# Delta rule: the last two elimination steps as whole 128x128 products instead of four 32-column slices a cell

## What was changed

The branch on `WHOLE` goes: steps 3 and 4 also take one product a cell, with all 128 columns of `Qd` as weights and the output on all 128 partitions. The moving data, the banks, their shapes and all waits and signals stay. A group's steps 3 and 4 have 16 products each in place of 64.

```diff
     LOWER, UPPER = slice(0, HALF), slice(HALF, P)
-    WHOLE = 3
     EIGHT = CELLS // 2
...
                         for i in range(TPB):
                             t = EIGHT * h + TPB * q + i
-                            if l < WHOLE:
-                                out = units.tile(x)[:, i * wide:(i + 1) * wide]
-                                last = mm(out.rearrange("p (w n) -> p w n", n=NEAR), Qd[:, t, :], LL[:, levels, t, :])
-                                continue
-                            for j in range(NEARS):
-                                out = units.tile(x)[near(j), i * wide:(i + 1) * wide]
-                                last = mm(out.rearrange("p (w n) -> p w n", n=NEAR), Qd[:, t, near(j)],
-                                          LL[:, levels, t, :])
+                            out = units.tile(x)[:, i * wide:(i + 1) * wide]
+                            last = mm(out.rearrange("p (w n) -> p w n", n=NEAR), Qd[:, t, :], LL[:, levels, t, :])
                         last.then_inc(units.written, 1)
```

## The program it belongs to

```python
q = l2norm(silu(conv(x @ Wq))) * DK ** -0.5      # B, T, 16 heads, 128; k alike, v without the norm
g = -exp(A_log) * softplus(x @ Wf1 @ Wf2 + dt_bias)   # decay, one value for 16 features
beta = sigmoid(x @ Wb)

def step(S, inp):
    qt, kt, vt, gt, bt = inp
    S = S * jnp.exp(gt)[..., None]
    err = jnp.einsum('bhk,bhkv->bhv', kt, S)
    delta = bt[..., None] * (vt - err)
    S = S + kt[..., None] * delta[:, :, None, :]
    ot = jnp.einsum('bhk,bhkv->bhv', qt, S)
    return (S, ot)
y = rmsnorm(o * silu(x @ Wg + bg)) * norm_w
x = x + y @ Wo
```

## Baseline

| | |
|---|---|
| time, median of 3 runs | 995.39 us (993.31 to 996.62) |
| profiled execution, its own time | 989.37 us |
| span of its slowest core (core 5) | 987.3 us; 961.9 to 987.3 over the cores |
| TensorE matmul busy | 834.8 us (85%), 9199 instructions |
| TensorE weight load busy | 602.2 us (61%), 9199 instructions |
| VectorE / ScalarE / GpSimd busy | 539.8 / 445.3 / 364.4 us |
| granted TensorE clock, mean of core 5 | 0.908 |

### Profiler output for the unedited kernel

How to read it: one execution, slowest core, us unless ns; L and a number is a source line. 1 busy time by engine, 2 the same in 40 slices (tenths; PEclk the granted TensorE clock), 3 DMA queues, 4 the chain that set the end, 5 groups by cost and what they waited for, 6 DMA issues and landing times. The chain is left out here.

```text
span 987.3 us, 22772 instructions; the slowest of 8 cores (961.9 to 987.3 us)
## 1 busy us (share of the span) xinstructions
PE 834.8 (85%) x9199; PEld 602.2 (61%) x9199; DVE 539.8 (55%) x1207; ACT 445.3 (45%) x1204; POOL 364.4 (37%) x328
## 2 busy tenths in 40 slices
PE   6567898969889688896968799559998999997998
PEld 4235666757567466674957556335565666666787
DVE  5866755679466676667614233368864333334211
ACT  4543564636556347463723322248862433333111
POOL 1549803598045962459702010466300000000122
PEclk9887888989799799999959789779998999997999
DMA  5267800088100761008190042167700044000560
GB/s 136 86 168 189 233 25 1 21 184 233 27 1 23 192 185 45 1 22 207 33 324 3 9 135 71 38 134 133 248 2 0 1 116 158 1 1 1 130 218 24
DMA packets 54599, 92.81 MB, mean 94 GB/s; under 512 B 7712, under 2 KB 24000, under 8 KB 54336
## 3 DMA queue, kind: packets, MB, share of 16 engines
q1 hardware_dynamic: 53840, 90.05, 33.8%
q0 software_dynamic: 384, 1.05, 0.3%
q10 hardware_dynamic: 272, 0.26, 0.1%
HBM read 85.42 MB, written 7.36 MB: 94 GB/s over the span
## 5 line engine op out<-in xcount | busy, mean ns | idle before, releaser
L713 POOL TENSOR_TENSOR KQ<-KT,dec 128x512 f32<-128x512 f32 x100 | 149.1, 1525 | 7.4 <-PE bankQ L1022 7.3
L1022 PE MATMUL bankP<-XT,W 128*128 128x512 f32 x192 | 107.3, 685 | 13.3 <-DVE VT L1397 7.8
L2186 POOL TENSOR_TENSOR e_sg<-e_sg,e_share 128x256 f32<-128x256 f32 x16 | 11.5, 725 | 207.0 <-DMA e_share_rem<-share 179.4
L887 ACT ACTIVATE R<-Rc 32x256 f32<-32x256 f32 x160 | 66.0, 412 | 29.8 <-DVE Rc L1564 27.8
L1022 PE MATMUL bankQ<-KQ 128*32 128x32 f32 (+2 forms) x2432 | 49.9, 214 | 29.9 <-issue 20.2
L769 POOL TENSOR_TENSOR yrs<-yms,mhalf 128x4 f32<-128x4 f32 x16 | 16.2, 1014 | 152.1 <-DVE yms L1418 152.1
L1022 PEld LDWEIGHTS bankQ<-KQ 128*32 128x32 f32 (+1 forms) x2432 | 44.2, 122 | 44.8 <-issue 31.2
L1022 PEld LDWEIGHTS bankP<-XT,W 128*128 128x128 f32 x192 | 36.4, 212 | 49.1 <-issue 28.3
L2831 ACT ACTIVATE c_s<-c_s,c_nmax 128x512 f32<-128x512 f32 x64 | 45.9, 717 | 24.1 <-DVE c_nmax L2909 24.1
L2126 PE MATMUL e_bank_up<-XT_hid,e_gu 128*128 128x256 f32 (+1 forms) x216 | 51.8, 398 | 2.1 <-DVE e_hT L2198 2.1
L2909 DVE CUSTOM_DVE_ANT_0 c_s<-c_bank_s,c_table 128x512 f32<-128x512 f32 x64 | 43.6, 685 | 9.5 <-PE c_bank_s L2743 8.0
(11 more groups left out here) (347 smaller groups left out, 2036.7 us busy)
## 6 DMA issues: line engine op xcount, KB each, us to landing
dec<-decay SPq DMA_DIRECT2D x128, 256.0 KB, 5.3
s_all<-in_L_ffn_all SPq DMA_DIRECT2D x9, 768.0 KB, 13.4
e_gu<-in_L_ffn_gate_up SPq DMA_DIRECT2D x9, 736.0 KB, 10.3
l_W<-in_L_ffn_kv_wT SPq DMA_DIRECT2D x8, 512.0 KB, 10.9
e_dn<-in_L_ffn_down SPq DMA_DIRECT2D x9, 384.0 KB, 10.0
W<-in_L_attn_Wv SPq DMA_DIRECT2D x4, 512.0 KB, 5.5
W<-in_L_attn_Wk SPq DMA_DIRECT2D x4, 512.0 KB, 7.9
W<-in_L_attn_Wq SPq DMA_DIRECT2D x4, 512.0 KB, 9.7
```

Source lines behind the costliest of these rows:

```text
L713: last = nc.gpsimd.tensor_tensor(out[:, v], a[:, v], b[:, v], ALU.mult)
L887: last = nc.scalar.activation(Qd[near(j), eight(h), near(j)], Rc[near(j), eight(h), :], ACT.Copy)
L1022: return nc.tensor.matmul(out, lhsT, rhs, start=first, stop=last)
```

## Measured

Run time went up by 1.2%.

The kernel with whole products in steps 3 and 4 takes 1002.32 us (median of 5 runs, 1000.8 to 1010.43), before 995.39 us. The ratio is 1.0116, 95% interval [1.0075, 1.0157]: slower by 1.2%, about 11.5 us (7.5 to 15.6 us by the interval), about twice the 5.6 us of the forecast. The two medians alone are 6.9 us apart; the text goes by the ratio. The profiled execution took 1002.32 us.

The account below looks back on a forecast made before the run. TensorE's queue was taken as the bound where the change acts: 8 us more for four groups, less 2.5 us for clock and issue, leaves 5.5 us. Predicted 1001 us, range 993 to 1006 us.

Parts of the forecast that it names:

- the pitch: Steps 3 and 4: a bank of full 128x128 products takes 0.89 us, with 64 and 32 columns as with 96.
- the sum of 8 us: Step 3 to join A: 9.5 us afterwards, adding 2.6 and 1.3 us, about 2 us a group over four groups.
- the 2.5 us taken off for clock and issue: Credit against the longer stretch, for fewer TensorE instructions and a better clock together; 5.5 us of loss is left.
- denser work may also keep the clock up: Projection of four instructions: 1.91 us ahead of these steps, 3.78 us after them at the lower level; part of 2.5 us.
- the issue waits: TensorE's queue: 768 of 9199 matmuls and as many weight loads removed may save waits elsewhere; part of 2.5 us.

## Review

### Why the direction came out as forecast and the size was about half of the measured

The forecast was 1001 us, 5.6 us over before: 8 us for a longer stretch from step 3 to join A, less 2.5 us for a better clock and fewer waits for issue. Measured was a ratio of 1.0116 [1.0075, 1.0157], about 11.5 us. All lengths below are means over the cores, summed over the four head groups; "low" is time at the lower of TensorE's two clock levels, and a "stop" is a wait of TensorE for issue of 0.6 us or more.

**The main cause is that whole 128x128 products hold TensorE longer, on the path: +8.3 us a core between step 3 and join A.** A bank of four cells takes 0.89 us with 128 columns of weights, however few columns it moves, against 0.45 us for step 3 and 0.27 us for step 4 in slices of 32 that run side by side. Summed over four groups the stretch went from 31.4 to 39.7 us, although 4.8 us of stops that the slices had in it went away. With two halves of 64 columns, which also run side by side, it is 29.9 us and the kernel is at 0.9937 of before, so it is the single file of full-width products that costs, not fewer instructions or a form other than slices. And the stretch is the path: slices that ScalarE delayed by 19.8 us there cost 25 us in time. Compared with the code moved to one and the same place by small filler products, whole products cost 16.5 us over slices by the medians, 980.61 to 997.09 us (1.0 to 3.9% by the interval of the slices' four runs). In the traces 10.1 us of it lie in this stretch.

**Right: the pitch and the sum of 8 us.** The prediction read from a 96-column bank that 64 and 32 columns would cost the same, and that the stretch would grow by about 2 us to 9.5 us a group; it grew by 2.1 us, to 9.9 us. Both ends were taken 0.3 to 0.5 us too short, for the two groups read on one core had 7.5 us before and the mean of all is 7.85, and the clock can fall before the stretch ends; the two misses cancelled, which was luck.

**Wrong: the 2.5 us taken off for clock and issue.** The step that failed was "denser work may also keep the clock up", by which the projection behind join A, seen at the lower level, was to speed up. After the change that projection ran at the lower level for all or most of its length in all 24 cases (8 cores, three groups), before in 13 of 24; its mean, to the start of the next product, went from 2.74 to 3.57 us, and the time at the lower level from join A to the far products from 14.7 to 26.1 us a core. That stretch grew by 2.3 us, although a stop of 3.1 us in the last group went away. The term had the wrong sign: -2.5 us was put down, and +2.3 us came, or about +5.4 us without that stop. Step 4 does most of it: with step 4 alone as whole products the low time is 21.2 us and 24 of 24 projections are at the lower level, with step 3 alone it is 14.2 us, as before. The prediction had two projections of one core, one at the higher level behind whole products of step 2 and one at the lower level behind slices, and read the difference as one of density. Over all cores the order is the other way: behind slices whose stops had been moved by 64 further small TensorE instructions a group the projection was at the lower level in 2 of 24 cases, behind halves of 64 columns in 17, behind whole products in 24. What decides it behind the slices of the kernel before is not shown: TensorE had waited for 1.4 to 4.5 us of the stretch where the low clock followed, and for 1.2 to 3.9 us where it did not.

**Half right: the issue waits.** The prediction held that fewer instructions may save waits for issue. Stops did go, 34.8 to 24.1 us a core, but 4.8 us of them stood in the stretch itself, where the sum already counted them. Elsewhere the rest gave nothing that can be seen: the unchanged stretches behind it grew (steps 0 to 2 by 2.7 us, the far products, scan and pairs by 1.3 us). When small filler products in the kernel with whole products brought the stops of one such stretch back (2.9 to 8.5 us), the time stayed the same, 1.0095 against 1.0116. And it is not the number of instructions that counts: slices with 64 instructions more a group had 20.2 us of stops.

**Not foreseen at all: where the stops lie.** They go by the count of TensorE instructions in steps of 256, and with half of the decay loads' traffic they took 18.6 us in place of 34.8 (one run). The slices with 64 further TensorE instructions a group, and no other change, ran at 0.9824 [0.9685, 0.9963] of the kernel before, in the middle value more than the whole effect asked about. Step 3 alone as whole products, 192 instructions a group fewer, came out at 0.992 and step 4 alone at 0.9975, although against slices in that same place they lose 1.0% and 1.5% in the middle values. The full change shortens a group by 384, one and a half spacings, and got little of that gain. So the price of the whole products has no single value: 16.5 us in one place, and about 9.4 us (0.95%, 5 to 14 us) where a filler kept the code of every group where it was before; the intervals of the two overlap.

Open: why the low clock follows the whole products of step 4. It follows a stretch of waits as well (slices delayed by ScalarE: 27.2 us low, 23 of 24 projections at the lower level), yet in the changed kernel TensorE is busy for 9.61 of 10.03 us ahead of it, and in two groups of one core, where the last bank of step 4 took 1.30 and 1.64 us in place of 1.06, the clock fell while TensorE was still at work on it. Open too is how the last 4 us of the mean spans, in steps 0 to 2 and behind the far products, share out between stops, clock and waits.

### What to carry to other kernels

With few moving columns, price a product by the pitch of its form in the trace, not by its work: here a full-width fp32 product took 112 ns whether it moved 96, 64 or 32 columns, and four slices of 32 columns on separate output partitions, four times the instructions, were cheaper than one of them. Before a gain or loss under 2% in an instruction-dense kernel is credited to an edit, look for TensorE's waits for issue at even spacing and repeat the comparison with the code moved by some cheap instructions. A longer stretch can cost once more when the clock falls behind it, so a term "the clock may improve" needs the granted clock right behind the changed stretch on every core, not on one.

### What the runs showed of the hardware

- TensorE's waits for issue of 0.6 us and more lie 123 to 131 matmuls apart, with as many weight loads, or two to ten times that (121 of 122 distances), 34.8 us a core in the kernel before. They stay with the same instructions when the count ahead of them changes by 256 or 768, and move when it changes by 64 or 192. The Trainium skill ("Runtime: NRT & Kernel Launch", Instruction fetch mechanics) states that instructions are refilled in blocks of 256, which agrees, and that crossing an edge is "mostly hidden", which these runs do not bear out: single stops took up to 5.38 us.
- Half of the decay loads' traffic took the stops from 34.8 to 18.6 us a core, in one run.
- A filler of 16 products of 32x32 a group, in a wait, made the kernel 1.8% faster (0.4 to 3.2%).
- The lower clock level came behind a stretch with waits (TensorE busy 7.40 of 13.42 us) and behind a busy one of whole products with 32 moving columns. The Trainium skill ("TensorE: Matmul & The Clock Gate", Part 1) tells of the low clock as the state behind idleness. The first case agrees; in the second TensorE was busy for 9.61 of 10.03 us ahead of it.
- Halves of 64 columns went at 0.49 us a bank of 16 matmuls, 31 ns each (32 moving columns); full-width products at 112 ns for 96, 64 and 32 moving columns, slices of 32 at 14 ns (64 moving columns) and 8 ns (32).
